# Last graph layer of a four-layer kernel: attention output computed feature-major with 32-column value strips

## The chip, the cores and the metric

One core of a Trainium2 chip runs the whole kernel. The metric is the time of one execution on the device in microseconds. The engines are named as in the profile: PE (TensorE, matrix products), PEld (its weight loads), DVE (VectorE), ACT (ScalarE), POOL (GpSimd), SP (the queue that issues the DMAs here).

## The reference

Input `x` is 64 graphs of 128 nodes with 256 features, `adj` one 128 x 128 matrix. Four layers follow, each `x = x + layer(relu(layernorm(x)), adj)`: graph attention, graph convolution, three steps of a gated graph unit, and multi-head attention, the one that is changed:

```
q, k, v = (x @ Wq + bq), (x @ Wk + bk), (x @ Wv + bv)      # 8 heads of 32
scores = einsum('bqhd,bkhd->bhqk', q, k) / sqrt(32)
scores = scores + (1.0 - adj) * -1e9
attn = softmax(scores, axis=-1)
out = einsum('bhqk,bkhd->bqhd', attn, v).reshape(b, n, d)
return out @ Wo + bo
```

## The kernel before

The 64 graphs stay in SBUF (`x_stream`). They are worked in 16 groups (`G`) of four graphs (`GB`, 512 tokens). Each layer is a block of its own; engines run their own instruction streams, ordered by semaphores alone, and the next block starts when all of them are through. Weights and activations of the projections are split in a high and a low part, so each projection is three products.

Layer 3 (`layer3`, from line 1235) takes two turns a group, `turn(g, e)` with e = 0 and 1, of two graphs each (`UB`); U = 2g + e counts them. In a turn TensorE works on several stages of the pipeline, in an order written out by hand (L1382):

- it turns the output of the turn before to feature-major (`turn_outputs`, 4 transposes into `pT[1]`),
- it transposes the probabilities of this turn, head row by head row (`probabilities`, r = 0 to 3, four transposes each, alternating between the banks `pT[0]` and `pT[1]`),
- between these it computes the scores of the next turn (`scores`, 16 products, two head rows at a time, into the banks `pS[0..3]`) and the output projection of the turn before (`project_outputs`, into `pJ[1]`),
- it attends: for each graph b, `attend` multiplies the transposed probabilities (stationary, 128 x 128) by the values (moving, 33 columns: 32 of the head and a column of ones in `c.v_aug`, which gives the row sum), into `pJ[b]`,
- between the two graphs and after them it turns the next group's tokens and projects its queries and keys (e = 0), or projects its values (e = 1), into the banks `pJ` and `pT[0]`.

A product of plain float32 shows as two records in the trace (two MATMUL and two LDWEIGHTS); one of the split kind (fp32r) and a transpose as one.

For each head row VectorE adds the mask to the scores out of PSUM and takes the row maximum (`mask_and_top`), GpSimd subtracts it (`shift`), and ScalarE takes the exponential into `prob[e]` (two buffers; `logit` has one). ScalarE copies the transposed probabilities to `probT`. VectorE inverts the row sums and scales (`outputs`, 0.42 us for one graph). ScalarE and VectorE copy the turned output as a high and a low part and add `bv` on the way (`take_outputs`). VectorE adds the projected output to `x_stream` (`add_outputs`), and SP stores it.

In layer 0 (`layer0`) the weights of the later layers are loaded, turned and split in its last groups, and TensorE gathers the first group of layer 1 (L380).

Of the kernel before, what the change touches and what calls it, by code (L numbers as in the profile page):

```python
# [100 lines left out]
def prepare(nc, t, c):  # L101

    with ExitStack() as ctx:
# [22 lines left out]
        @block.gpsimd  # L126
        def _(pool):
            pool.memset(c.ident[:], 0.0).then_inc(cleared, 1)
            pool.memset(c.eps[:], EPS).then_inc(cleared, 1)
            pool.memset(c.power[:], -0.5).then_inc(cleared, 1)  # L130
            pool.memset(c.minus[:], -1.0).then_inc(cleared, 1)
            pool.wait_ge(cleared, 1)
            pool.affine_select(out=c.ident[:], in_=c.ident[:], compare_op=ALU.not_equal, fill=1.0,
                               base=0, pattern=[[-1, N]], channel_multiplier=1).then_inc(ident_ready, 1)
            pool.memset(c.v_aug[:], 1.0).then_inc(cleared, 1)
# [82 lines left out]
def layer0(nc, t, c, gth):  # L218
# [5 lines left out]
    with ExitStack() as ctx:  # L224
# [20 lines left out]
        straight_raw = [sb(k, [128, C, D]) for k, _ in straight]  # L245
        biases = 4 + len(b_raw)
# [8 lines left out]
         straight_lo, biases_ready, last_bhw_ready) = map(sem, (  # L255
            'straight_landed', 'gated_landed', 'biases_landed', 'sums_ready', 'turned_ready', 'gated_hi', 'gated_lo',
            'straight_hi', 'straight_lo', 'biases_ready', 'last_bhw_ready'))
# [26 lines left out]
        def _(pe):  # L284
# [88 lines left out]
            turn_weights((4,))  # L373

# [10 lines left out]
        def _(act):  # L385
# [111 lines left out]
            act.mul(c.bq[:], b_raw['bq'][:], float(HD) ** -0.5).then_inc(biases_ready, 1)  # L497
            take_weights((4,))
# [43 lines left out]
        def _(dve):  # L542
# [121 lines left out]
            low_weights((4,))  # L664

# [201 lines left out]
def take_value(act, c, bank, half):  # L867

    return act.activation(c.v_aug[:, 2 * half:2 * half + 2, :, 0:HD].rearrange("p b h d -> p (b h) d"),
                          bank[:].rearrange("p (m d) -> p m d", d=HD), ACT.Copy)  # L870
# [364 lines left out]
def layer3(nc, c, att, out):  # L1235
# [6 lines left out]
    UB = GB // 2  # L1242
    with ExitStack() as ctx:
# [5 lines left out]
        logit = sb("logit", [128, HR, UB * C, N])  # L1249
        prob = [sb(f"prob{e}", [128, HR, UB * C, N]) for e in range(2)]  # L1250
        top = sb("top", [128, HR, UB * C])
        probT = sb("probT", [128, HR, UB * C * N])
        rtotal = sb("rtotal", [128, UB, H])
        o = sb("o", [128, UB, D])
# [3 lines left out]
        pJ = [bank(f"pJ{k}") for k in range(2)]  # L1258
        v_banks = [pT[0], pJ[0]]
# [3 lines left out]
        (biased, s_ready, masked, top_ready, shifted, prob_ready, pt_ready, probT_ready, pv_ready, rtotal_ready,  # L1263
         o_ready, ot_ready, oT_hi_ready, oT_lo_ready, w_ready, x_ready, stored) = (
            ctx.enter_context(nc.semaphore("l3_" + n)) for n in (
                'biased', 's_ready', 'masked', 'top_ready', 'shifted', 'prob_ready', 'pt_ready', 'probT_ready',
                'pv_ready', 'rtotal_ready', 'o_ready', 'ot_ready', 'oT_hi_ready', 'oT_lo_ready', 'w_ready', 'x_ready',
                'stored'))
# [3 lines left out]
        def over_turns(eng, turn):  # L1272

            turn(0, 0)
            turn(0, 1)
            with eng.Fori(1, G - 1) as g:  # L1276
                turn(g, 0)
                turn(g, 1)
            turn(G - 1, 0)
            turn(G - 1, 1)  # L1280

        def coming(g, e):

            return (g, 1) if e == 0 else (g + 1, 0) if exists(g + 1) else None

        @block.tensor
        def _(pe):
            def turn_tokens(g):

                pe.wait_ge(normed, g * GB + GB)  # L1290

                need(pe, probT_ready, (2 * g - 1) * HR)
                for k in range(C):
                    for b in range(GB):
                        last = pe.transpose(pT[k][:, b * N:b * N + N], xn[:, b, k * 128:k * 128 + 128], c.ident[:])  # L1295
                    last.then_inc(t_ready, 1)

            def project(weight, ready, left, count):
                for co in range(C):
                    need(pe, left, count + co + 1)  # L1300
                    project_feature(pe, pJ[co], weight, hT, co).then_inc(ready, 1)

            def queries_and_keys(g):
                pe.wait_ge(hT_hi_ready, g * C + C)
                pe.wait_ge(hT_lo_ready, g * C + C)
                project(c.wq, q_ready, o_ready, (g - 1) * 2 * UB)
                project(c.wk, k_ready, qT_ready, g * C)

            def values(g, half):

                if half == 0:
                    pe.wait_ge(probT_ready, (2 * g - 1) * HR + 3)
                else:
                    pe.wait_ge(o_ready, (2 * g - 1) * UB + 1)
                for b in (2 * half, 2 * half + 1):
                    last = project_values(pe, v_banks[half], c.wv, hT, b)
                last.then_inc(v_ready, 1)

            def scores(g, e, first):

# [4 lines left out]
                need(pe, masked, (U - 1) * HR + first + 2)  # L1325

                for b in range(UB):
                    for k in range(C):
                        for r in (first, first + 1):
                            cols = slice((e * UB + b) * N, (e * UB + b) * N + N)  # L1330
                            at = (b * C + k) * N
                            last = pe.matmul(pS[r][:, at:at + N], qT[r * HD:r * HD + HD, k, cols],  # L1332
                                             kT[r * HD:r * HD + HD, k, cols], start=True, stop=True)
                            if b * C + k == UB * C - 1:
                                last.then_inc(s_ready, 1)

            def turn_outputs(U):


                pe.wait_ge(o_ready, (U + 1) * UB)  # L1340
                for k in range(C):
                    for b in range(UB):
                        last = pe.transpose(pT[1][:, (k * UB + b) * N:(k * UB + b) * N + N],  # L1343
                                            o[:, b, k * 128:k * 128 + 128], c.ident[:])
                last.then_inc(ot_ready, 1)

            def project_outputs(U):
                pe.wait_ge(oT_hi_ready, U * C + C)
                pe.wait_ge(oT_lo_ready, U * C + C)
                for b in range(UB):  # L1350
                    todo = [(k, wi, mi) for k in range(C) for wi, mi in ((0, 0), (0, 1), (1, 0))]
                    for n, (k, wi, mi) in enumerate(todo):
                        last = pe.matmul(pJ[1][:, b * D:b * D + D], oT[mi][:, k, b * N:b * N + N], c.wo[wi][:, k, :],  # L1353
# [3 lines left out]
            def probabilities(g, e, heads):  # L1357

                U = 2 * g + e
                for r in heads:  # L1360
                    pe.wait_ge(prob_ready, U * HR + r + 1)
                    if r == 1:
                        need(pe, oT_lo_ready, U * C)
                    if r >= 2:
                        pe.wait_ge(probT_ready, U * HR + r - 1)
                    for m in range(UB * C):
                        last = pe.transpose(pT[r % 2][:, m * N:m * N + N], prob[e][:, r, m, :], c.ident[:])  # L1367
                    last.then_inc(pt_ready, 1)

            def attend(g, e, b):  # L1370

                U = 2 * g + e
                for r in range(HR):
                    if b == 0:
                        pe.wait_ge(probT_ready, U * HR + r + 1)
                    for k in range(C):
                        at, m = (k * HR + r) * (HD + 1), b * C + k
                        last = pe.matmul(pJ[b][:, at:at + HD + 1], probT[:, r, m * N:m * N + N],  # L1378
                                         c.v_aug[:, e * UB + b, k * HR + r, :], start=True, stop=True)
                last.then_inc(pv_ready, 1)  # L1380

            def turn(g, e):  # L1382
                U = 2 * g + e
                nxt = coming(g, e)
                later = not isinstance(g, int) or U > 0
                if later:
                    turn_outputs(U - 1)
                if e == 0:
                    pe.wait_ge(v_taken, g * 2 + 1)
                probabilities(g, e, (0,))  # L1390

                if nxt:
                    scores(*nxt, 0)
                if e == 0:
                    pe.wait_ge(v_taken, g * 2 + 2)
                if later:
                    project_outputs(U - 1)
                probabilities(g, e, (1,))
                if nxt:
                    scores(*nxt, 2)  # L1400
                probabilities(g, e, (2, 3))
                attend(g, e, 0)
                if exists(g + 1):
                    if e == 0:
                        turn_tokens(g + 1)
                    else:
                        values(g + 1, 0)
                need(pe, x_ready, U)
                attend(g, e, 1)
                if exists(g + 1):  # L1410
                    if e == 0:
                        queries_and_keys(g + 1)
                    else:
                        values(g + 1, 1)

            scores(0, 0, 0)
            scores(0, 0, 2)
            over_turns(pe, turn)
            turn_outputs(2 * G - 1)
# [3 lines left out]
        def _(act):  # L1423
            def take_tokens(g):
                for k in range(C):
# [209 lines left out]
```

## Time and profile before

| | |
|---|---|
| three runs | 1602.9, 1604.1, 1602.16 us (median 1602.9) |
| profiled execution, span from the first to the last instruction | 1600.6 us, 2.3 us under the median |
| mean granted TensorE clock | 0.979 |
| layer 3, 1107.9 to 1600.6 | 492.7 us |
| PE busy over the span | 1528.0 us (95%) |
| DVE, ACT, POOL busy over the span | 1055.5 (66%), 930.6 (58%), 426.5 us (27%) |
| between 1136 and 1578: PE, DVE, ACT, POOL busy | 97%, 59%, 51%, 35% |

Times in the trace count from the first instruction. A record of TensorE lasts longer than its place in the stream, as products are pipelined; how fast a stage goes is read from the starts of the stages.

### The profile page before, as it was taken

Reading aid. Unit: us, or ns where it says so; the run is one execution under the profiler, and the core shown is the slowest. Engines: PE = TensorE matmul, PEld = TensorE weight load, DVE = VectorE, ACT = ScalarE, POOL = GpSimd, SP = SyncE. Lnnn points to the kernel's source line nnn. Section 1 sums busy time; section 2 is a strip of 40 time slices with the busy share of each in tenths; the row PEclk is TensorE's granted clock in tenths of the full one; section 3 lists DMA queues with packets and bytes.
Section 4 is the critical chain, followed back from the end, with each engine's and each line's share of the span. In section 5 each row is a group of like instructions: output and inputs, shape, how many; then the busy total and the mean of one; then the engine's idle time right before and its main releaser. Section 6 shows DMA issues by size and latency. Waiting matters only on the chain. (4 is left out here: it accounts for less than half of the span.)

```text
span 1600.6 us, 27599 instructions
## 1 busy us (share of the span) xinstructions
PE 1528.0 (95%) x9557; PEld 1311.3 (82%) x9557; DVE 1055.5 (66%) x2076; ACT 930.6 (58%) x1732; POOL 426.5 (27%) x463
## 2 busy tenths in 40 slices
PE   5999879999999999999999999998999999999997
PEld 3666679788888888888888888887989889889887
DVE  3899989656757567575675756757556655655653
ACT  4888856556656565565655656554454555545543
POOL 2699968200001000010000100002233333333331
PEclk9999989999999999999999999998899999999998
DMA  9000000000000000000000000000000000000000
GB/s 307 11 1 0 0 1 0 1 1 1 1 0 0 0 0 0 0 0 0 0 0 0 0 0 0 1 0 1 14 14 20 20 13 20 20 13 20 20 13 27
DMA packets 23083, 21.59 MB, mean 13 GB/s; under 512 B 3328, under 2 KB 22144, under 8 KB 23040
## 3 DMA queue, kind: packets, MB, share of 16 engines
q1 hardware_dynamic: 23040, 21.05, 4.1%
q8 instruction: 23, 0.38, 0.1%
q14 instruction: 20, 0.16, 0.0%
HBM read 12.66 MB, written 8.39 MB: 13 GB/s over the span
## 5 line engine op out<-in xcount | busy, mean ns | idle before, releaser
L198 POOL TENSOR_TENSOR l_ve<-l_mv,eps 128x4 f32<-128x4 f32 x32 | 16.0, 500 | 778.5 <-DVE l_mv L190 778.5
L1484 POOL TENSOR_TENSOR l_logit<-l_logit,l_top 128x512 f32<-128x512 f32 x128 | 130.6, 1042 | 302.0 <-DVE l_top L1531 302.0
L1163 DVE TENSOR_TENSOR l_aT_lo<-l_pT,l_aT_hi 128x512 fp32r<-128x512 f32 x94 | 63.6, 690 | 123.9 <-ACT l_aT_hi L1078 123.9
L1461 ACT ACTIVATE l_probT<-l_pT 128x512 f32<-128x512 f32 x128 | 73.3, 598 | 120.3 <-PE l_pT L1367 120.2
L1378 PE MATMUL l_pJ<-v_aug,l_probT 128*128 128x33 f32 x1024 | 122.8, 276 | 0.0
L1378 PEld LDWEIGHTS l_pJ<-v_aug,l_probT 128*128 128x128 f32 x1024 | 122.7, 196 | 0.0
L1548 DVE SCALAR_TENSOR_TENSOR l_oT_lo<-l_pT,bv,l_oT_hi 128x256 fp32r<-128x256 f32 x64 | 28.0, 479 | 137.3 <-ACT l_oT_hi L1445 137.3
L1171 DVE TENSOR_TENSOR l_d<-l_hv,l_hT 128x1024 f32<-128x1024 f32 x48 | 58.9, 1227 | 75.3 <-ACT l_hv L1086 74.8
L1086 ACT ACTIVATE l_hv<-l_pH,bh 128x512 f32<-128x512 f32 x96 | 66.2, 690 | 68.7 <-PE l_pH L945 68.7
L1092 ACT ACTIVATE l_hT_hi<-l_hT 128x512 fp32r<-128x512 f32 x64 | 39.6, 633 | 103.3 <-DVE l_hT L1179 103.3
L985 PEld LDWEIGHTS l_pT<-adjT,l_nat 128*128 128x128 f32 x752 | 90.1, 192 | 5.3 <-issue 2.7
L985 PE MATMUL l_pT<-adjT,l_nat 128*128 128x128 f32 x752 | 91.8, 275 | 0.0
L1078 ACT ACTIVATE l_aT_hi<-l_pT 128x512 fp32r<-128x512 f32 x94 | 54.2, 592 | 62.6 <-PE l_pT L985 62.6
L1524 DVE TENSOR_TENSOR l_logit<-l_pS,mask 128x512 f32<-128x512 f32 x128 | 82.2, 684 | 10.8 <-PE l_pS L1332 10.2
L1452 ACT ACTIVATE l_prob<-l_logit 128x512 f32<-128x512 f32 x128 | 77.2, 631 | 18.9 <-POOL l_logit L1484 17.7
L1112 ACT ACTIVATE l_r<-l_pR,br 128x512 f32<-128x512 f32 x96 | 62.1, 680 | 37.0 <-PE l_pR L945 35.6
L1531 DVE TENSOR_REDUCE l_top<-l_logit 128x4 f32<-128x512 f32 x128 | 81.2, 676 | 0.0
L1332 PE MATMUL l_pS<-l_kT,l_qT 32*128 32x128 f32 x1024 | 76.9, 292 | 4.0 <-PEq L886 2.7
L945 PE MATMUL l_pR<-l_hT_hi,u3T_hi 128*128 128x512 f32 x192 | 76.1, 397 | 3.9 <-PEq L687 3.9
L945 PE MATMUL l_pH<-l_rh_hi,u5T_hi 128*128 128x512 f32 x192 | 79.6, 415 | 0.0
L1200 DVE TENSOR_TENSOR l_rh<-l_r,l_hT 128x512 f32<-128x512 f32 x96 | 63.2, 686 | 24.6 <-ACT l_r L1112 24.6
L945 PE MATMUL l_pH<-l_aT_hi,w5T_hi 128*128 128x512 f32 x192 | 79.2, 413 | 0.0
(252 smaller groups left out, 4617.7 us busy)
## 6 DMA issues: line engine op xcount, KB each, us to landing
x_stream<-in_x SPq DMA_DIRECT2D x16, 512.0 KB, 8.5
out<-x_stream SPq DMA_DIRECT2D x32, 256.0 KB, 2.1
l_raw_w<-in_L_gnn_w_w SPq DMA_DIRECT2D x3, 512.0 KB, 8.6
l_raw_u<-in_L_gnn_u_w SPq DMA_DIRECT2D x2, 256.0 KB, 8.9
a_bc<-in_L_gnn_a SPq DMA_DIRECT2D x1, 256.0 KB, 4.4
W<-in_L_gnn_W SPq DMA_DIRECT2D x1, 256.0 KB, 5.4
l_L_gnn_Wq<-in_L_gnn_Wq SPq DMA_DIRECT2D x1, 256.0 KB, 8.8
l_L_gnn_Wk<-in_L_gnn_Wk SPq DMA_DIRECT2D x1, 256.0 KB, 8.4
```

The source lines that it names most:

```text
L945: ins = pe.matmul(out[:], weight[wi][:, k, co * 128:co * 128 + 128], moving[mi][:, k, :], start=first and n == 0, stop=last and n == len(t ...
L985: last = pe.matmul(pT[k][:, b * N:b * N + N], nat[:, b, k * 128:k * 128 + 128], c.adjT[:], start=True, stop=True)
L1086: act.activation(hv[:, co, :], pH[co][:], ACT.Tanh, bias=c.bh[:, co:co + 1]).then_inc(hv_tanh, 1)
L1163: dve.tensor_tensor(aT[1][:, k, :], pT[k][:], aT[0][:, k, :].bitcast(F32), ALU.subtract).then_inc(a_lo_ready, 1)
L1200: dve.tensor_tensor(rh[:, co, :], r[:, co, :], hT[q][:, co, :], ALU.mult).then_inc(rh_ready, 1)
L1332: last = pe.matmul(pS[r][:, at:at + N], qT[r * HD:r * HD + HD, k, cols], kT[r * HD:r * HD + HD, k, cols], start=True, stop=True)
L1378: last = pe.matmul(pJ[b][:, at:at + HD + 1], probT[:, r, m * N:m * N + N], c.v_aug[:, e * UB + b, k * HR + r, :], start=True, stop=True)
L1452: act.activation(flat(prob[e][:, r]), flat(logit[:, r]), ACT.Exp).then_inc(prob_ready, 1)
L1461: act.activation(probT[:, r, :], pT[r % 2][:], ACT.Copy).then_inc(probT_ready, 1)
L1484: pool.tensor_tensor(logit[:, r], logit[:, r], bcast(top[:, r], N), ALU.subtract).then_inc(shifted, 1)
L1524: dve.tensor_tensor(logit[:, r], pS[r][:].rearrange("p (m n) -> p m n", n=N), bcast_mid(c.mask[:], UB * C), ALU.add).then_inc(masked, 1)
L1531: dve.tensor_reduce(top[:, r], logit[:, r], AX.X, ALU.max).then_inc(top_ready, 1)
```

## The change

Attention is computed with the values as the stationary side, one strip of 32 columns for each head, and the transposed probabilities as the moving side (128 columns). The four heads of a strip row go to four 32-partition strips of one bank `pO`, so the output comes out feature-major, for the whole turn in one bank, and the output transposes go. The column of ones goes too: VectorE sums the rows of the probabilities (`totals`), ScalarE repeats the inverses to 32 columns for each head (`wide`), TensorE transposes that (`spread_totals`), ScalarE copies it to SBUF (`spread`), and VectorE multiplies `pO` by it. The low part of the output is subtracted by GpSimd (`low_outputs`). `bv` is left out of it; `bv @ Wo` is computed once in layer 0 and added to `bias3`. Tokens, queries, keys and values are projected into the score banks `pS`, after the masks have read them and before the next scores; the tokens of a group are turned a turn earlier than before, at the end of the odd turn, and the output projection has a bank of its own.

Diff, cut to its core:

```diff
# layer 0
+            pe.wait_ge(straight_landed, len(straight) * 16)
+            pe.wait_ge(bv_wide_ready, C)
+            pe.wait_ge(gated_lo, 3)
+            for k in range(C):
+                last = pe.matmul(pW[0][:, 0:D], bv_wide[:, k, :], straight_raw[3][:, k, :], start=(k == 0),
+                                 stop=(k == C - 1))
+            last.then_inc(bv_out_ready, 1)
...
             act.mul(c.bq[:], b_raw['bq'][:], float(HD) ** -0.5).then_inc(biases_ready, 1)
+            for k in range(C):
+                act.activation(bv_wide[:, k, :], c.ident[:], ACT.Identity, scale=0.0, bias=c.bv[:, k:k + 1]
+                               ).then_inc(bv_wide_ready, 1)
...
             low_weights((4,))
+            dve.wait_ge(biases_landed, biases * 16)
+            dve.wait_ge(bv_out_ready, 1)
+            dve.tensor_tensor(c.bias3[:], pW[0][:, 0:D], c.bias3[:], ALU.add).then_inc(bias3_ready, 1)
# layer 3, TensorE
+            def queries_and_keys(g):
+                pe.wait_ge(hT_hi_ready, g * C + C)
+                pe.wait_ge(hT_lo_ready, g * C + C)
+                for co in range(C):
+                    pe.wait_ge(masked, (2 * g - 1) * HR + co + 1)
+                    project_feature(pe, pS[co], c.wq, hT, co).then_inc(q_ready, 1)
+                for co in range(C):
+                    pe.wait_ge(masked, (2 * g - 1) * HR + co + 3)
+                    project_feature(pe, pS[2 + co], c.wk, hT, co).then_inc(k_ready, 1)
...
+            def scores(g, e):
                 U = 2 * g + e
                 pe.wait_ge(qT_ready, g * C + C)
                 pe.wait_ge(kT_ready, g * C + C)
+                if e:
+                    pe.wait_ge(v_taken, g * 2 + 2)
+                    if exists(g + 1):
+                        pe.wait_ge(hT_hi_ready, (g + 1) * C + C)
+                        pe.wait_ge(hT_lo_ready, (g + 1) * C + C)
+                for first in (0, 2):
...
+            def attend(g, e):
+                pe.wait_ge(v_taken, g * 2 + 1 + e)
+                pe.wait_ge(probT_ready, U * HR + HR)
+                need(pe, o_ready, U)
+                for b in range(UB):
                     for k in range(C):
+                        at, m = (k * UB + b) * N, b * C + k
+                        for r in range(HR):
+                            head = (k * HR + r) * HD
+                            last = pe.matmul(pO[r * HD:r * HD + HD, at:at + N],
+                                             c.v[:, e * UB + b, head:head + HD], probT[:, r, m * N:m * N + N],
+                                             start=True, stop=True)
+            def spread_totals(U):
+                pe.wait_ge(wide_ready, U + 1)
+                for b in range(UB):
+                    for k in range(C):
+                        at, m = (k * UB + b) * N, b * C + k
+                        last = pe.transpose(pT[0][:, at:at + N], wide[:, m].rearrange("p r d -> p (r d)"), c.ident[:])
...
             def turn(g, e):
+                probabilities(U, e, (0, 1))
                 if nxt:
+                    scores(*nxt)
+                probabilities(U, e, (2, 3))
+                if not isinstance(g, int) or U > 0:
+                    project_outputs(U - 1)
+                attend(g, e)
+                spread_totals(U)
+                if e == 0 and exists(g + 1):
+                    queries_and_keys(g + 1)
+                elif exists(g + 1):
+                    values(g + 1)
+                    if exists(g + 2):
+                        turn_tokens(g + 2)
# ScalarE
             def turn(g, e):
+                take_probabilities(U)
+                widen_totals(U)
                 if nxt:
+                    exponentials(U + 1, 1 - e, range(3))
+                take_spread(U)
+                if nxt:
+                    exponentials(U + 1, 1 - e, (3,))
                 if e == 0 and exists(g + 1):
+                    take_queries(g + 1)
+                elif exists(g + 1):
+                    take_values(g + 1, 0)
+                take_outputs(U)
+                if e == 0 and exists(g + 1):
+                    take_keys(g + 1)
+                elif exists(g + 1):
+                    take_values(g + 1, 1)
+                    if exists(g + 2):
+                        take_tokens(g + 2)
# GpSimd
             def turn(g, e):
                 if nxt:
+                    shift(U + 1)
+                low_outputs(U)
                 if e == 0 and exists(g + 1):
                     bias(g + 1)
# VectorE
             def turn(g, e):
                 if nxt:
+                    mask(U + 1, 0)
+                    mask(U + 1, 1)
+                    maxima(U + 1, 0)
+                    maxima(U + 1, 1)
+                    mask(U + 1, 2)
+                if not isinstance(g, int) or U > 0:
                     add_outputs(U - 1, (U - 1) * UB, g if e else g - 1)
                 if nxt:
+                    mask(U + 1, 3)
+                    maxima(U + 1, 2)
+                    maxima(U + 1, 3)
+                if e == 0 and exists(g + 2):
+                    norm(g + 2)
+                scale_outputs(U)
+                if nxt:
+                    totals(U + 1, 1 - e)
+                if e and exists(g + 2):
+                    take_tokens(g + 2)
+            norm(1)
+            mask(0, 0)
...
+            take_tokens(1)
+            totals(0, 0)
             over_turns(dve, turn)
```

## Rows read from the trace of the kernel before

**Rows 1.** Chain of waits, one group of layer 3: start us, us, what.
```profile
1281.40 5.79 PE l_pJ L845 x24
...
1289.69 1.65 PE l_pJ L1353 x12
...
1291.78 1.09 PE l_pS L1332 x16
1292.87 1.02 PE l_pT L1367 x8
1293.89 1.71 PE l_pJ L1378 x16
1295.60 1.50 PE l_pT L854 x12
...
1308.54 0.91 PE l_pT L1295 x8
...
1311.20 0.95 PE l_pJ L845 x3
```

**Rows 2.** Timeline of an odd turn: start us, us, engine, line, operation, tiles, [idle before].
```profile
1288.14 1.16 PE L1332 MATMUL l_pS<-l_kT,l_qT 32*128 32x128 f32 x16
...
1289.56 1.29 DVE L1524 TENSOR_TENSOR l_logit<-l_pS,mask 128x512 f32<-128x512 f32 x2
1290.77 1.27 DVE L1531 TENSOR_REDUCE l_top<-l_logit 128x4 f32<-128x512 f32 x2
...
1291.53 2.04 POOL L1484 TENSOR_TENSOR l_logit<-l_logit,l_top 128x512 f32<-128x512 f32 x2 [8.26 <-DVE l_top L1531]
1291.71 1.16 PE L1332 MATMUL l_pS<-l_kT,l_qT 32*128 32x128 f32 x16
...
1291.95 0.68 DVE L1555 TENSOR_TENSOR x_stream<-l_pJ,x_stream 128x512 f32 x1
...
1292.99 1.29 DVE L1524 TENSOR_TENSOR l_logit<-l_pS,mask 128x512 f32<-128x512 f32 x2 [0.35 <-PE l_pS L1332]
```

**Rows 3.** Timeline, layer 0: a product with two rows.
```profile
80.48 1.15 PE L307 MATMUL y<-l_rows_b,l_rows_a 2*128 2x128 f32 x8
```

**Rows 4.** Groups by shape: count, busy us, mean ns; exponential (layer 3), split (layer 0).
```profile
L1452 ACT ACTIVATE l_prob<-l_logit 128x512 f32<-128x512 f32 x97 | 58.6, 632 | 10.4 <-POOL l_logit L1484 9.3
L514 POOL TENSOR_TENSOR wo_lo<-l_L_gnn_Wo,wo_hi 128x512 fp32r<-128x512 f32 x1 | 1.3, 1267 | 0.0
```

**Rows 5.** PE in stretches: from:to, us, busy (count), granted clock, DMA share, GB/s.
```profile
196.00:198.00 2.00, 2.00 (x8) 0.65 0.00 0
198.00:200.00 2.00, 1.65 (x7) 0.50 0.00 0
200.00:202.00 2.00, 1.78 (x16) 1.00 0.02 4
1136.00:1578.00 442.00, 427.27 (x3695) 1.00 0.05 18
1578.00:1580.00 2.00, 1.24 (x9) 0.75 0.00 0
...
1584.00:1586.00 2.00, 2.00 (x12) 0.54 0.00 0
```

**Rows 6.** Timeline: the two pauses ahead of those stretches.
```profile
195.52 0.48 PE L331 MATMUL l_pO<-l_hw,l_probT 128*128 128x256 f32 x1 [2.35 <-ACT l_probT L423]
1579.28 0.48 PE L1343 MATMUL l_pT<-ident,l_o 128*128 128x128 f32 x1 [0.76 <-DVE l_o L1541]
```

**Rows 7.** Timeline: scores of group 1 and of group 15, last addition.
```profile
1138.93 0.38 PE L1332 MATMUL l_pS<-l_kT,l_qT 32*128 32x128 f32 x2
1556.35 0.38 PE L1332 MATMUL l_pS<-l_kT,l_qT 32*128 32x128 f32 x2
1597.20 0.69 DVE L1555 TENSOR_TENSOR x_stream<-l_pJ,x_stream 128x512 f32<-128x512 f32 x1 [3.08 <-PE l_pJ L1353]
```

**Rows 8.** Timeline, end of layer 0.
```profile
204.58 0.66 DVE L594 TENSOR_TENSOR w5T_lo<-l_pW,w5T_hi 128x512 fp32r<-128x512 f32 x1
211.97 0.20 POOL L203 TENSOR_TENSOR nmr<-l_out_neg,rstd 128x4 f32<-128x4 f32 x1
```

More of the change, by code:

```diff
@@ L1242, in layer3 @@
     UB = GB // 2
+    M = UB * C
     with ExitStack() as ctx:
@@ L1275, in over_turns, with token_banks @@
             turn(0, 1)
-            with eng.Fori(1, G - 1) as g:
+            with eng.Fori(1, G - 2) as g:
                 turn(g, 0)
                 turn(g, 1)
-            turn(G - 1, 0)
-            turn(G - 1, 1)
+            for g in (G - 2, G - 1):
+                turn(g, 0)
+                turn(g, 1)
         def coming(g, e):
             return (g, 1) if e == 0 else (g + 1, 0) if exists(g + 1) else None
+        def token_banks(g):
+            return pT if isinstance(g, int) and g == 1 else pS[2:]
         @block.tensor
@@ L1290, in turn_tokens @@
                 pe.wait_ge(normed, g * GB + GB)
-                need(pe, probT_ready, (2 * g - 1) * HR)
+                banks = token_banks(g)
                 for k in range(C):
+                    if banks is not pT:
+                        pe.wait_ge(masked, (2 * g - 2) * HR + 3 + k)
                     for b in range(GB):
-                        last = pe.transpose(pT[k][:, b * N:b * N + N], xn[:, b, k * 128:k * 128 + 128], c.ident[:])
+                        last = pe.transpose(banks[k][:, b * N:b * N + N], xn[:, b, k * 128:k * 128 + 128], c.ident[:])
                     last.then_inc(t_ready, 1)
[L1298 to L1301, printed above, removed]
             def queries_and_keys(g):
@@ L1305, in queries_and_keys, with values @@
                 pe.wait_ge(hT_lo_ready, g * C + C)
[L1306 to L1319, printed above, removed]
+                for co in range(C):
[4 more added lines that the diff above has]
+                    project_feature(pe, pS[2 + co], c.wk, hT, co).then_inc(k_ready, 1)
+            def values(g):
+                for half in range(2):
+                    pe.wait_ge(masked, 2 * g * HR + half + 1)
+                    for b in (2 * half, 2 * half + 1):
+                        last = project_values(pe, pS[half], c.wv, hT, b)
+                    last.then_inc(v_ready, 1)
+            def scores(g, e):
                 U = 2 * g + e
@@ L1324, in scores @@
                 pe.wait_ge(kT_ready, g * C + C)
[L1325 to L1335, printed above, removed]
@@ new lines, in probabilities @@
+            def probabilities(U, p, heads):
+                for r in heads:
+                    pe.wait_ge(prob_ready, U * HR + r + 1)
+                    if r == 0:
+                        need(pe, spread_ready, U)
+                    else:
+                        need(pe, probT_ready, (U - 1) * HR + 4 if r == 1 else U * HR + r - 1)
+                    for m in range(M):
+                        last = pe.transpose(pT[r % 2][:, m * N:m * N + N], prob[p][:, r, m, :], c.ident[:])
+                    last.then_inc(pt_ready, 1)
@@ L1498, in _ @@
             bias(0)
-            shift(0, 0)
+            shift(0)
             over_turns(pool, turn)
@@ new lines, in maxima, with totals @@
+            def maxima(U, r):
+                dve.wait_ge(masked, U * HR + r + 1)
+                dve.tensor_reduce(top[:, r], logit[:, r], AX.X, ALU.max).then_inc(top_ready, 1)
+            def totals(U, p):
+                for r in range(HR):
+                    dve.wait_ge(prob_ready, U * HR + r + 1)
+                    dve.tensor_reduce(total[:, r], prob[p][:, r], AX.X, ALU.add).then_inc(total_ready, 1)
+                dve.wait_ge(total_ready, U * HR + HR)
+                need(dve, wide_ready, U)
+                dve.reciprocal(rtotal[:], total[:]).then_inc(rtotal_ready, 1)
```

247 lines of the change are left out of this document (94 added, 153 removed).

## The prediction

> **What bounds the kernel now.** I read the page's busy shares first, then the chain of waits, then the timeline of one group of layer 3, then the stretches with the granted clock. The whole change lies in layer 3, apart from a few instructions in layer 0. Layer 3 runs 16 groups of four graphs, two turns each. In the chain of waits [rows 1] nearly every piece is TensorE's, and the same piece (24 projection matmuls, L845) comes again after 1311.20 - 1281.40 = 29.80 us. So TensorE's issue order sets the period. What is not TensorE's in a group is about 1.3 us: ScalarE's and VectorE's copies of the turned output, for which the output projection waits twice. The pieces to carry on, in us: projections of queries and keys 5.79, output projection 1.65 (1.60 without its lead), 16 score records 1.09, 8 transposes 1.02, attention of one graph 1.71, one half of the values 1.50, token transposes 0.91 [rows 1].
>
> Attention costs 1.71 for 16 records of 33 columns, 107 ns each [rows 1]; a record with 128 columns costs no less: 8 records of the two-row product take 1.15, of which the last one's tail is about 0.3 [rows 3]. So it is the 128-column stationary load that is paid for there, and not the 33 columns.
>
> **The change, part by part.** *Attention.* Two times 1.71 a turn go. In place stand 32 records, each a 32-column stationary strip against 128 moving columns. No row shows column strips. One after another at 107 ns they cost 32 x 0.107 + 0.2 = 3.6. The score products lie in two row strips at a time and issue 16 records in 1.16, against 8 records in 1.15 where all use the same rows [rows 2, 3]: 54 ns a record, which gives 32 x 0.054 + 0.2 = 1.9. Four at a time would give 1.1. I take 1.9, the pace of the nearest row, and keep 1.1 and 3.6.
>
> The scores' row shows that strips run side by side; the Trainium skill (TensorE: Matmul & The Clock Gate, Measured speedup vs the span model) gives 2.38 times for three column strips, which would make the 3.6 about 1.5, an estimate from that page; the sum below would be some 6 us lower by it.
>
> *Output.* The four transposes of the output (0.44) are replaced by four transposes of the spread totals (0.44): nothing. The waits of the output projection (about 0.5 each) go, since its input is now copied on ScalarE and split on GpSimd (1.27 [rows 4]) at the end of the turn before, over 3 us ahead of it.
>
> *TensorE alone.* A group would be 2 x (1.96 scores + 1.02 + 1.02 + 1.60 + 1.9 + 0.44) + 5.79 + 2.97 + 0.91 = 25.6.
>
> *The new wait.* Projections and token transposes now land in the score banks, so the scores of every second turn wait until the values and the next group's tokens have left them. VectorE takes the tokens last in its queue, after the row sums. I walk the odd turn (e=1) from the start of its scores. First mask at 1.28; two masks 1.21 and two maxima 1.18 [rows 2] make 3.67; third mask 4.27; the addition waits for the output projection (1.96 + 1.02 + 1.60 = 4.6) and ends at 5.3; fourth mask 5.9. GpSimd's third shift starts 0.76 after the maximum does and takes 1.02 [rows 2]: 7.7. Exponential 0.63 [rows 4]: 8.3. ScalarE's copy of the spread totals, about the same: 8.9. Scaling, like the addition's 0.68 [rows 2]: 9.6. Four row sums at the maxima's 0.59: 12.0. Reciprocal, 0.3: 12.3. Two token steps, like masks 0.60 and 0.69: 13.6. The next scores start at 13.7. TensorE has 1.96 + 1.02 + 1.60 + 1.9 + 0.44 + 2.97 + 0.91 + 1.02 = 11.8 to do in that time. So it stands still for 1.9 us, in front of the scores, with everything of its queue behind them.
>
> The even turn is TensorE's: 1.96 + 1.02 + 1.60 + 1.9 + 0.44 + 5.79 = 12.7, then 0.95 from the end of the key matmuls to the scores (1287.19 to 1288.14 [rows 1, 2]): 13.7. ScalarE's queue (fourth exponential 9.5, two queries, the output, two keys) allows 13.0 at best. GpSimd has 13 of 27 us in a group, VectorE about 20: neither is full. Period 27.4; with 1.1 for the attention 26.7; with 3.6 it is 15.4 + 14.2 = 29.6, as the spread totals then come 0.5 later.
>
> Here the trace leads: the odd turn's 13.7 against TensorE's 11.8. It agrees with the Trainium skill (TensorEngine Tiling, PSUM Bottleneck), by which packing the array moves the limit to the engines that empty PSUM; without it the sum would go by 25.6 and come out some 25 us lower.
>
> *The clock.* From 1136 to 1578 the granted clock is 1.00, 2.4 GHz [rows 5]. Where TensorE paused it fell to 0.50 (1.2 GHz): after the 2.35 us ahead of 195.52 it was down from about 196.6 to 200.0, and at 1579, within the 0.76 us ahead of 1579.28 that followed the last but one attention, until about 1585.8 [rows 5, 6]. Here the pause is 1.9 us behind 1.9 us of nothing but transposes: between those two. At half clock TensorE loses half of the time: 1.7 or 3.4 us. I charge the mean, 2.6, in every second group: 1.3. Bounds: nothing, and 3.4 in every group. Period 28.7.
>
> *Start and end.* Between the scores of groups 1 and 15 lie 1556.35 - 1138.93 = 14 x 29.8 us [rows 7]. Ahead of it the new order puts the second group's norm, eight mask and maximum steps and its token steps before the first transposes (about 2.4 + 4.8 + 1.3 = 8.5 us after the start at 1107.9, against 5.8 now), but the first turn's attention at half clock is shorter (2 x 1.9 against 2 x 3.4) and it has fewer waits: -2, bounds -5 and +3. Behind it, now 1597.20 + 0.69 - 1556.35 = 41.5: the new last turns are 11.4 (the values' copies) + 11.7 to the output projection + 9.2 for projection, attention, spread, scaling, split, projection, addition = 32.3 at full clock, 36.9 with those TensorE pieces at half: -5, bounds -9 and -3.
>
> *Layer 0.* Two small copies on ScalarE, 4 records of 256 columns on TensorE (behind the weight split that ends at 205.24) and one addition on VectorE are hidden: the layer ends with GpSimd's last norm factors at 212.17 [rows 8], and TensorE, with 1.8 us more and 3.8 us of gathering at half clock, is through by 210.9. Without that cover they cost at most 2. The dropped memset is off any chain.
>
> **Sum.** 14 x (28.7 - 29.8) = -15.4; -2 - 5 = -7; the profiled span 1600.6 becomes 1578. The runs' median, 1602.9, is 2.3 over the span: 1580.5.
>
> **The rivals.**
> *The clock holds.* For it: 1.9 us is shorter than the 2.35 that is known to bring it down. Against it: the transposes ahead of the pause, and 0.76 us sufficed at 1579. Then 14 x (27.4 - 29.8) - 7 = -40.6: 1562; with four strips at a time 14 x 3.1 + 7 = 50: 1552.
> *The clock falls in every group and stays down as from 1579 (slower).* The place is the scores of the even turn; the even turn is TensorE's own, so each lost us is a us of the period. 27.4 + 3.4 = 30.8: +14 - 7 = +7: 1610. Three times the shorter stretch would be 5.1: 32.5, 1634. It decides from a loss of 2.4 + 0.5 = 2.9 us a group on. Against it: the output projection comes 3 us after the scores start, and at 1582 to 1585 it was followed by the full clock.
> *The strips don't run side by side.* 3.6 us of attention: 29.6, the pause shrinks to 0.7 and the clock holds: 14 x -0.2 - 4 = -7: 1596. Against it: the scores.
>
> **How the numbers follow.** Forecast (period 27.7 to 29.5) 0.45, its own range 1565 to 1593; clock holds 0.27; slower rival 0.18; no overlap 0.10. I predict 1581 us. The range leaves out the worst of the slower rival and the best of the holding clock: 1553 to 1612. 0.2% is 3.2 us, about what a measurement of this kernel can tell from no change: faster 0.75 (forecast, held clock, half of the third), same 0.08, slower 0.17.
>
> **What would show it.** Attention near 1.9 us a turn (1.1, 3.6 for the others). TensorE idle about 2 us ahead of the scores of each second turn, released by VectorE's token step, and no other wait over 0.5. A group of 27 to 29.5 us. A granted clock under 1.00 in about half of the groups, just after those pauses. It is wrong if another wait appears (the output projection behind GpSimd's split, the projections behind late masks), or if the clock is down for most of a group.

## The result, and the profile after

The changed kernel takes 1556.8 us (median of four runs, 1555.2 to 1558.7) against 1603.0 us (four runs on the same chip): a ratio of 0.972, 95% interval 0.970 to 0.973, 46 us less. The time lies inside the range on record; the gain is a little more than twice the 22 us of the forecast. The profiled execution took 1555.2 us, 2.1 over its span of 1553.1.

Two lines of the page: busy time, share and count for each engine; and the granted clock in 40 slices of the span, in tenths.

```profile
PE 1451.7 (93%) x9561; PEld 1220.8 (79%) x9561; DVE 1110.9 (72%) x2077; ACT 946.5 (61%) x1766; POOL 467.1 (30%) x494
PEclk9999979999999999999999999999889999999999
```

TensorE lost 76 us of work, VectorE gained 55. Now one group of layer 3 in the timeline (start us, us, engine, line, operation, tiles; in brackets idle time ahead and its releaser). The scores at 1236.86 and 1262.31 are those of an even turn, at 1249.06 those of an odd one, with the prediction's naming.

```profile
1236.86 1.72 PE L1353 MATMUL l_pS<-l_kT,l_qT 32*128 32x128 f32 x32 [2.91 <-DVE l_hT_lo L1553]
1238.52 1.09 PE L1367 MATMUL l_pT<-ident,l_prob 128*128 128x128 f32 x8
1239.36 0.36 PE L1378 MATMUL l_pW<-wo_hi,l_oT_hi 128*128 128x256 f32 x1
...
1240.97 1.08 PE L1393 MATMUL l_pO<-l_probT,v 128*32 128x128 f32 x32
1241.98 0.66 PE L1404 MATMUL l_pT<-ident,l_wide 128*128 128x128 f32 x4
...
1248.07 1.04 PE L1367 MATMUL l_pT<-ident,l_prob 128*128 128x128 f32 x8
1249.06 1.72 PE L1353 MATMUL l_pS<-l_kT,l_qT 32*128 32x128 f32 x32
...
1257.72 0.69 DVE L1581 TENSOR_TENSOR l_o<-l_pO,l_spread 128x512 f32<-128x512 f32 x1 [1.77 <-issue]
1258.33 2.45 DVE L1570 TENSOR_REDUCE l_total<-l_prob 128x4 f32<-128x512 f32 x4
1260.99 1.22 DVE L1553 SCALAR_TENSOR_TENSOR l_hT_lo<-l_pS,l_hT_hi 128x512 fp32r<-128x512 f32 x2
1262.31 2.44 PE L1353 MATMUL l_pS<-l_kT,l_qT 32*128 32x128 f32 x32 [2.91 <-DVE l_hT_lo L1553]
```

Attention [rows 1: 1.71 for one graph] takes 1241.98 - 1240.97 = 1.01 us for two graphs. The output projection has lost its waits. In front of the scores of each even turn TensorE stands still for 2.91 us, until VectorE has split the tokens, which it does behind the four row sums. The same turns in stretches (us, busy time of PE, PEld, DVE, ACT, POOL, then granted clock, DMA share, GB/s) show what follows the pause:

```profile
1236.86:1249.06 12.20, 12.20 (x121) 10.42 (x121) 10.89 (x18) 7.59 (x14) 5.52 (x6) 1.00 0.06 21
1249.06:1262.31 13.25, 10.34 (x129) 9.68 (x129) 10.25 (x18) 8.82 (x17) 7.57 (x6) 1.00 0.06 20
1262.31:1276.09 13.78, 13.78 (x120) 11.90 (x121) 10.89 (x18) 7.47 (x14) 5.51 (x6) 0.88 0.06 19
...
1142.75:1517.94 375.19, 334.52 (x3474) 299.61 (x3473) 293.72 (x500) 228.91 (x421) 182.38 (x155) 0.95 0.06 20
```

The even turn takes 12.20 at a clock of 1.00 and 13.78 where it fell behind the pause (0.88). Of the 14 groups between the scores of group 1 (1142.75) and of group 15 (1517.94), 12 are of the second kind and two of the first. The mean period is 375.19 / 14 = 26.80, with 25.45 for a group whose clock held.

The rest is in rows outside the groups: the boundaries of the layers and the last addition,

```profile
209.97 0.20 POOL L202 TENSOR_TENSOR nmr<-l_out_neg,rstd 128x4 f32<-128x4 f32 x1
210.51 4.70 POOL L760 TENSOR_TENSOR x_stream<-x_stream,bias 128x1024 f32<-128x1024 f32 x2 [0.34 <-SPq L702]
1115.78 2.64 PE L1353 MATMUL l_pS<-l_kT,l_qT 32*128 32x128 f32 x32 [2.67 <-PEq L900]
1549.65 0.69 DVE L1587 TENSOR_TENSOR x_stream<-l_pW,x_stream 128x512 f32<-128x512 f32 x1 [5.04 <-PE l_pW L1378]
```

and products of layer 2, whose code did not change. First the kernel before, then the changed one:

```profile
603.17 0.39 PE L945 MATMUL l_pZ<-l_aT_hi,w3T_hi 128*128 128x512 f32 x1
603.39 0.39 PE L945 MATMUL l_pZ<-l_aT_lo,w3T_hi 128*128 128x512 f32 x1
603.62 0.39 PE L945 MATMUL l_pZ<-l_aT_hi,w3T_lo 128*128 128x512 f32 x1
603.86 0.39 PE L945 MATMUL l_pZ<-l_aT_hi,w3T_hi 128*128 128x512 f32 x1
```

```profile
603.78 0.39 PE L959 MATMUL l_pZ<-l_aT_hi,w3T_hi 128*128 128x512 f32 x1
604.01 0.39 PE L959 MATMUL l_pZ<-l_aT_lo,w3T_hi 128*128 128x512 f32 x1
604.25 0.39 PE L959 MATMUL l_pZ<-l_aT_hi,w3T_lo 128*128 128x512 f32 x1
604.48 0.39 PE L959 MATMUL l_pZ<-l_aT_hi,w3T_hi 128*128 128x512 f32 x1
```

Three products take 0.69 us before and 0.70 after; over all of layers 1 and 2 the median distance between the starts of two such products is 229 and 233 ns. It looks like nothing, but there are 2904 such products, and 2904 x 4 ns is 11.6 us: from GpSimd's first step of layer 1 to the first scores of layer 3 it is 1107.90 - 212.51 = 895.4 before and 1115.78 - 210.51 = 905.3 after. So the spans differ by:

| part | forecast, us | measured, us |
|---|---|---|
| layer 0 | 0 | 210.51 - 212.51 = -2.0 |
| layers 1 and 2 | 0 (no step) | 905.3 - 895.4 = +9.9 |
| layer 3, scores of group 0 to those of group 1 | -2 | 26.97 - 31.03 = -4.1 |
| 14 periods | -15.4 | 375.2 - 417.4 = -42.2 |
| scores of group 15 to the end | -5 | 35.1 - 44.3 = -9.1 |
| span | -22 | -47.5 |

### The profile page after: what moved, and what is told of

Same layout as the page of the kernel before. It is cut to its first block and busy times, and to the rows that moved or that the text cites. A ratio compares the mean times of both kernels' runs of the same rounds, so it can differ in the third digit from the quotient of the medians.

```text
span 1553.1 us, 27770 instructions
## 1 busy us (share of the span) xinstructions
PE 1451.7 (93%) x9561; PEld 1220.8 (79%) x9561; DVE 1110.9 (72%) x2077; ACT 946.5 (61%) x1766; POOL 467.1 (30%) x494
## 5 line engine op out<-in xcount | busy, mean ns | idle before, releaser
L197 POOL TENSOR_TENSOR l_ve<-l_mv,eps 128x4 f32<-128x4 f32 x32 | 6.5, 203 | 787.8 <-DVE l_mv L189 787.8
L1353 PE MATMUL l_pS<-l_kT,l_qT 32*128 32x128 f32 x1024 | 61.1, 301 | 44.5 <-DVE l_hT_lo L1553 40.7
L1353 PEld LDWEIGHTS l_pS<-l_kT,l_qT 32*128 32x128 f32 x1024 | 54.7, 201 | 50.6 <-issue 50.6
L1367 PE MATMUL l_pT<-ident,l_prob 128*128 128x128 f32 x512 | 79.7, 306 | 7.6 <-DVE l_hT_lo L1553 4.0
L1220 DVE TENSOR_TENSOR l_rh_lo<-l_rh,l_rh_hi 128x512 fp32r<-128x512 f32 x96 | 61.9, 687 | 24.8 <-ACT l_rh_hi L1132 24.8
```

What stands on the lines that cost most here:

```text
L1367: last = pe.transpose(pT[r % 2][:, m * N:m * N + N], prob[p][:, r, m, :], c.ident[:])
```

## The experiments

Twelve kernels ran. Edits are shown shortened. The questions: how much of the attention is overlap of strips; what the pause costs, and what of it the clock; why two untouched layers became slower; and which kernel follows from that. "Period" is the mean of the 14 groups.

**Strips in pairs.** In `attend`:

```diff
-  for b: for k: for r in range(HR):
+  for pair in ((0, 1), (2, 3)): for b: for k: for r in pair:
```

> The changed kernel with the attention products in another order: strips 0 and 1 for all graphs and halves, then strips 2 and 3, so that at most two strips can be at work side by side, as in the scores. Theory (attention was mis-sized since four strips run at once): 32 records take 1.7 to 1.9 us instead of 1.01, the pace of the scores' rows (1.66 for 32). The even turn, TensorE's own, grows by 0.7 to 0.9; the odd turn, which waits on VectorE, does not, as the spread totals are turned by 1255.3 and ScalarE copies them at 1257.05. 15 groups: +10 to +14 us, 1567 to 1571. Rival 1 (the 32-column load is cheap by itself and the order does not matter): 1.0 us, 1557. Rival 2 (the first strip pair can't overlap with the second at all and loads stall): 3.6 us, near 1590.

Measured: 1568.3 us (ratio to before 0.979, 0.977 to 0.982), period 27.70. The timeline has the 32 records and the transposes behind them:

```profile
1229.82 1.54 PE L1393 MATMUL l_pO<-l_probT,v 128*32 128x128 f32 x32
1231.30 0.66 PE L1404 MATMUL l_pT<-ident,l_wide 128*128 128x128 f32 x4
```

1.48 us instead of 1.01; the odd turn stays at 13.26. The theory held for the strips, with pairs somewhat quicker than the scores' pace. That the time met its 1567 to 1571 is in part luck: of the 0.90 us by which the period grew, 0.47 is the longer attention (the even turn with a fall of the clock is 14.23, against 13.76). The rest is the clock, which fell in all 14 groups and for longer in two of them (28.99 and 29.13 us).

**One strip after another.** The same, with r outermost.

> The changed kernel with the attention products sorted by strip: eight products into strip 0, then eight into strip 1 and so on, so that hardly two strips are at work side by side. Theory (overlap of strips is what makes attention cheap): 32 records take 3.4 to 3.7 us, the 107 ns a record of the kernel before, the even turn grows by 2.4 to 2.7 and the odd turn by at most 0.4 (ScalarE's copy of the spread totals then comes last): 1593 to 1602. Rival (a column strip is only cheap because its load is 32 columns): 1557 to 1568.

Measured: 1566.1 us (0.979, 0.977 to 0.981), period 27.27.

```profile
1231.77 2.46 PE L1393 MATMUL l_pO<-l_probT,v 128*32 128x128 f32 x32
1234.16 0.66 PE L1404 MATMUL l_pT<-ident,l_wide 128*128 128x128 f32 x4
```

2.39 us, 75 ns a record on the mean: neither 3.4 to 3.7 nor 1.0. The starts of the single records in the three traces tell why. In each order they fall into four series of eight, which are read here as the four strips, with about 109 ns from one record of a series to its next. In the changed kernel the four series start within 20 ns of each other; in pairs the second two start 475 ns behind the first; here each starts 467 ns behind the one before, when that is half through, so that two strips are at work most of the time. So a record that loads 32 columns is no cheaper in its strip than the 107 ns of the kernel before [rows 1], and overlap is what makes attention cheap. The theory was right in this, and its time was missed because this order still lets neighbouring strips overlap. The even turn with a held clock is 13.57, that is 12.20 + 1.38, all of it on the path. That this kernel is no slower than the pairs comes from the clock in the profiled executions: its pause is 1.5 us, and the clock fell behind it in 4 of 14 groups, against all 14 behind the 2.45 us of the pairs' kernel.

**TensorE busy in the pause.** Ten products of 512 columns that nobody reads, ahead of the wait:

```diff
 if e:
     pe.wait_ge(v_taken, g * 2 + 2)
+    need(pe, o_ready, U - 1)
+    for _ in range(10):
+        pe.matmul(pO[:], c.wq[0][:, 0, 0:128], c.wq[0][:] as 512 columns, start=True, stop=True)
     wait for hT_hi and hT_lo of the next group
```

> The changed kernel with ten extra products of 128 x 512 columns in the pause ahead of the scores (2.3 us of 2.91), into the attention's bank, whose content is not used at that time. Theory (in 12 of 14 groups the clock falls behind the pause, and this costs 27.03 - 25.45 = 1.58 us a group): with TensorE at work the granted clock stays at 1.00, each period is 25.4 to 25.6, and the time falls by 12 x 1.5 = 18 to 19 us: 1538. Rival (the fall has another cause than the pause, or the two short periods are shorter for another reason): the falls stay and the time is 1557 to 1560.

Measured: 1538.2 us (0.961, 0.958 to 0.964). From the scores of group 1 to those of group 15:

```profile
1140.69:1497.36 356.67, 349.95 (x3613) 306.26 (x3613) 293.39 (x501) 229.63 (x421) 183.04 (x155) 1.00 0.06 21
```

The clock is 1.00 throughout, the period 25.48 in every group, as the changed kernel has it where its clock held. So the falls cost 14 x (26.80 - 25.48) = 18.5 us, and the pause causes them.

**One wait moved.** The values lay in banks `pS[0]` and `pS[1]`, the tokens in `pS[2]` and `pS[3]`; only the second half of the scores needs the latter.

```diff
   if e: wait for v_taken (values)
-  if e: wait for hT_hi, hT_lo (tokens)
   for first in (0, 2):
+      if e and first: wait for hT_hi, hT_lo (tokens)
```

> The changed kernel with one wait moved: the scores that wait for the next group's tokens wait only ahead of their second half (head rows 2 and 3, whose banks hold the tokens), not ahead of the first (whose banks held the values). Theory (the pause of 2.91 us is VectorE's token step alone): the first 16 records run at once behind the transposes, in the pause, and 2.1 us of idle remain ahead of the second 16; the even turn falls by 0.8, the odd turn stays at 13.26: 15 x 0.8 = 12 us less, 1545. If the clock then holds in all groups, the 12 falls of 1.58 us each go too, and it is 1526. Rival (the values' copy on ScalarE, also awaited, ends no earlier than the tokens): nothing moves, 1557.

Measured: 1545.2 us (0.965, 0.963 to 0.968), period 26.09. The waits of TensorE over twelve groups (total us, times, longest):

```profile
PE l_pS L1353 <- DVE l_hT_lo L1553: 16.7, 12, 1.4
PE l_pS L1353 <- ACT v L884: 5.7, 12, 0.5
```

Of 2.91 us of pause 1.9 are left, now in two pieces. The clock still fell in 9 of the 14 groups. That the time is the theory's 1545 is in part luck: a group whose clock held takes 25.0, only 0.4 less than the 25.45 of the changed kernel where 0.8 was expected. This gives about 6 of the 10 us saved in the 14 groups, and the rest comes from fewer falls.

**The place of the tiles.** The values' tile lost its columns of ones: 4096 instead of 4224 bytes a partition. All tiles allocated later, those of layers 1 and 2 among them, moved down by 128 bytes, from 96 to 224 modulo 256; the weights lie ahead of it and did not move. The pad undoes that:

```diff
 c.v = sb("v", [128, GB, D])
+c.pad = sb("pad", [128, 32])
```

> The changed kernel with 32 unused floats (128 bytes a partition) behind the values' tile, so that every tile that is allocated later, those of layers 1 and 2 among them, lies where it lay in the kernel before; no instruction differs. In the trace of the changed kernel the split products of 512 columns in layers 1 and 2, whose code did not change, start 233 ns apart, against 229 ns before, and the two layers take 905.3 us against 895.4. Theory: the pace hangs on where the tiles lie. Then the products are back at 229 ns, layers 1 and 2 at about 895.5, and the time falls by 9.9 us and about 1 more in layer 3 (24 such products a group): 1546 us. Rival: the pace is that of the program's length or of the execution; then 233 ns stay and the time is 1557.

Measured: 1549.5 us (0.967, 0.964 to 0.971; four runs from 1543.1 to 1554.5). Layers 1 and 2 take 893.5 us, with products 229 ns apart:

```profile
602.86 0.39 PE L959 MATMUL l_pH<-l_aT_lo,w5T_hi 128*128 128x512 f32 x1
603.09 0.39 PE L959 MATMUL l_pH<-l_aT_hi,w5T_lo 128*128 128x512 f32 x1
603.32 0.39 PE L959 MATMUL l_pH<-l_aT_hi,w5T_hi 128*128 128x512 f32 x1
603.55 0.39 PE L959 MATMUL l_pH<-l_aT_lo,w5T_hi 128*128 128x512 f32 x1
```

But layer 3 gave 14 x (27.25 - 26.80) = 6.3 us back, at a lower clock:

```profile
1129.23:1510.77 381.54, 339.54 (x3473) 306.58 (x3473) 293.69 (x500) 229.24 (x421) 182.25 (x155) 0.92 0.06 19
```

So the pace theory held for the two layers and missed the time, as the falls came to lie otherwise: in the profiled execution the clock fell in all 14 groups, and for longer in four of them (28.1 us). Two kernels take that apart. With pad and busy pause together:

> Both of the first edits: the 128 unused bytes behind the values, and the ten extra products in the pause. The pad alone brought layers 1 and 2 back to 229 ns a product, but layer 3 lost 6.4 us by falls of the clock that came to lie otherwise (period 27.25 against 26.80). Theory (pace by place, and clock by the pause, are separate): with the clock held in layer 3 the 10 us of the pad are seen whole: 1538.2 - 10 - 1 = 1527, the period 25.4. Rival (the tiles of layer 3 are themselves slower at the other place): the period stays at 27 with a clock of 1.00, 1549.

Measured: 1526.5 us (0.952, 0.950 to 0.954), period 25.40: 11.7 us under the busy pause alone. And the same pad in the kernel *before*, which puts its tiles to the bad place:

> The kernel before with 128 unused bytes behind its values' tile, which puts the tiles of layers 1 and 2 where they lie in the changed kernel, modulo 256 bytes; no instruction differs. Theory (the pace of the 512-column products hangs on the place): they start 233 ns apart, layers 1 and 2 take 10 us longer, 1612 to 1613. Rival (the place matters only together with the changed kernel's code): 1602.

Measured: 1614.5 us (1.008, 1.006 to 1.009), slower by 12.3 us, with the pace of the changed kernel:

```profile
603.08 0.39 PE L945 MATMUL l_pR<-l_aT_hi,w4T_hi 128*128 128x512 f32 x1
603.31 0.39 PE L945 MATMUL l_pR<-l_aT_lo,w4T_hi 128*128 128x512 f32 x1
603.54 0.39 PE L945 MATMUL l_pR<-l_aT_hi,w4T_lo 128*128 128x512 f32 x1
603.78 0.39 PE L945 MATMUL l_pR<-l_hT_hi,u3T_hi 128*128 128x512 f32 x1
```

**Queues reordered.** With pad and moved wait:

```diff
 # VectorE
-  mask 0, 1; max 0, 1; mask 2; add_outputs; mask 3; max 2, 3
+  mask 0, 1; max 0, 1; mask 2, 3; max 2, 3; add_outputs
-  odd turn: totals 0, 1, 2, 3; reciprocal; take_tokens
+  odd turn: totals 0, 1; take_tokens; totals 2, 3; reciprocal
 # ScalarE, odd turn
-  exp 0, 1, 2; spread; exp 3; values 0; outputs; values 1; tokens
+  exp 0, 1; values 0; exp 2; spread; exp 3; values 1; tokens; outputs
```

> Pad and moved wait together, and the queues of the odd turn in another order: VectorE adds the output behind the last maximum, and takes the tokens ahead of the last two row sums; ScalarE takes each half of the values and the tokens as early as it can, ahead of its copy of the output. Theory (the odd turn is VectorE's and ScalarE's chain of 13.26 us, TensorE has only 10.34 us of work in it): the chain loses the addition's 0.7 and 1.2 of row sums, 11.4 to 12; the even turn, less the first half of the scores, is 11.4. Period 22.8 to 23.5 while the clock holds, the time 1549 - 14 x 3.7 to 4.4 = 1487 to 1498; with a fall of 1.6 in every group 1510 to 1520. Rival (another engine, GpSimd's shifts or ScalarE, sets the chain): the period stays near 25 to 26.5, 1530 to 1540.

Measured: 1502.5 us (0.938, 0.936 to 0.939), the best kernel of the study, 54 us under the changed one. Period 23.79: the order of the queues was a limit, as the theory said, but its 22.8 to 23.5 and 1487 to 1498 were missed by a little. A stretch of 14 groups, and the rows around one pause:

```profile
1133.97:1467.08 333.11, 321.06 (x3473) 286.09 (x3473) 287.75 (x500) 228.32 (x421) 181.56 (x155) 1.00 0.07 22
...
1309.48 0.69 DVE L1588 TENSOR_TENSOR l_o<-l_pO,l_spread 128x512 f32<-128x512 f32 x1 [2.27 <-issue]
1312.79 1.16 PE L1353 MATMUL l_pS<-l_kT,l_qT 32*128 32x128 f32 x16 [0.84 <-DVE l_hT_lo L1558]
1313.78 0.25 DVE L1580 RECIPROCAL l_rtotal<-l_total 128x16 f32<-128x16 f32 x1
1325.57 0.69 DVE L1564 TENSOR_TENSOR l_logit<-l_pS,mask 128x512 f32<-128x512 f32 x1 [0.42 <-PE l_pS L1353]
```

The pause is down to 0.84 us, and behind that the clock stayed at 1.00 in all 14 groups without any extra work. Four extra products in it:

> The kernel just before with four extra products of 512 columns (0.93 us, content not used) in what is left of the pause, between the two halves of the scores. Theory: the rest of the pause is 0.8 to 1 us, so the extra work costs at most 0.1 a group and holds the clock at 1.00: 1487 to 1500. Rival (the shorter pause alone no longer brings the clock down): equal to the kernel without them within 3 us, or up to 3 us slower.

Measured: 1508.1 us (0.941, 0.940 to 0.943), period 23.95: the rival holds for the clock, but the extra work costs 5.6 us where it allowed 3: 0.16 a group, and 4.2 us between the scores of group 0 and those of group 1 (30.74 against 26.57).

**One row sum fewer ahead of the tokens** (`take_tokens` behind total 0):

> The reordered kernel (1502.5, period 23.82, 0.84 us of pause left ahead of the second half of the scores) with VectorE's token steps one place earlier, behind the first row sum instead of the second. ScalarE's copy of the first tokens is through at 1310.84, the sum that now stands ahead of VectorE's steps ends at 1310.7. Theory (VectorE's queue is still what is late): the second half of the scores starts 0.6 to 0.7 earlier and the period is 23.1 to 23.3: 14 x 0.6 = 8 to 9 us less, 1494. Rival (the even turn's VectorE chain takes it back): 1500 to 1503.

Measured: 1507.1 us (0.943, 0.940 to 0.945), period 24.00. The theory fell, and the time lies above the rival's 1500 to 1503 too. TensorE's waits for VectorE shrank (6.4 us in all against 11.0), but from its scaling to its reciprocal VectorE takes 1311.68 - 1307.14 = 4.54 us against 1313.78 - 1309.48 = 4.30, 0.15 of it a wait for ScalarE's copy. The period grew by the same 0.2; that VectorE's chain sets it is read from this and not tested:

```profile
1307.14 0.69 DVE L1588 TENSOR_TENSOR l_o<-l_pO,l_spread 128x512 f32<-128x512 f32 x1 [2.26 <-issue]
...
1308.57 1.29 DVE L1558 SCALAR_TENSOR_TENSOR l_hT_lo<-l_pS,l_hT_hi 128x512 fp32r<-128x512 f32 x2 [0.15 <-ACT l_hT_hi L1438]
...
1311.68 0.26 DVE L1580 RECIPROCAL l_rtotal<-l_total 128x16 f32<-128x16 f32 x1
```

**Two more places.** The same kernel with a pad of 8 words, and the reordered one with 48:

> The same kernel with 32 unused bytes behind the values in place of 128: the tiles of layers 1 and 2 then start at 0 modulo 256 bytes, where they start at 96 in the kernel before (229 ns a product) and at 224 in the changed one (233 ns). Theory A (a tile that starts at such a boundary is read no slower than either): 225 to 229 ns, 0 to 10 us less than with 128 bytes. Theory B (only the one place, 96, is good, or the pace goes by the distance from the weights' tiles): 233 ns and 10 us more.

> The reordered kernel (1502.5, with the tiles of layers 1 and 2 at 96 modulo 256 bytes) with 192 unused bytes behind the values in place of 128: the tiles start at 160. Of the three places tried, 96 gave products of 512 columns 229 ns apart, 224 gave 233 and 0 gave 235. Theory A (only one place in the four is good): 233 to 236 ns and 1513 to 1516. Theory B (0 and 224, next to the boundary, are the bad ones): 229 ns and 1502 to 1503.

Measured: 1516.6 us (0.948, 0.945 to 0.950) and 1511.3 us (0.943, 0.941 to 0.946), 9.5 and 8.8 us more than with the pad of 32 words. Theory B held for the first, and for the second theory A, with a pace and a time just under its ranges. Over the fourteen kernels:

| start of the tiles, modulo 256 | 512-column products, ns | layers 1 and 2, us |
|---|---|---|
| 96: before, and five kernels with the pad of 32 words | 229 | 892.4 to 895.4 |
| 224: the changed kernel, four without a pad, before with a pad | 233 | 904.9 to 907.2 |
| 0 | 235 | 905.9 |
| 160 | 232 | 905.1 |

## Why the prediction was right or wrong

**The bound now, and the sign: right.** TensorE's order set the period, and taking work off it made the kernel faster.

**Attention at 1.9 us: the step that failed.** The prediction took the score products' pace of two strips and put the case of four at a time at its lower bound, 1.1. Measured 1.01: four strips do run side by side. Its price of a record that has no other strip beside it was right (107 ns against 109 in one strip), and so was the way from there to its lower bound; what failed is the choice of two strips at a time, from the scores, for a case with four. In the even turn, TensorE's own, 0.9 of the 1.5 us between 13.7 and 12.20 are this. The rest are smaller pieces taken too long: scores 1.66 instead of 1.96, transposes 0.84 instead of 1.02.
The Trainium skill (TensorE: Matmul & The Clock Gate, LDWEIGHTS (loading the stationary operand)) says that the time of a load goes with the columns of the stationary side; the loads in the traces go that way (median 110 ns with 32 columns in the changed kernel, 192 with 128 in the kernel before), but in its strip a record comes no faster for it. The figure that the prediction did weigh, 2.38 times for three column strips (the same page, Measured speedup vs the span model), pointed the right way: four strips side by side take 1.01 us where 32 x 0.109 + 0.2 = 3.7 is an estimate for none, 3.7 times as much.

**The new wait: right in place and cause, and longer.** VectorE's token step holds the scores of every even turn. The chain came out at 13.26 instead of 13.7; TensorE had 10.34 of work in it instead of 11.8, and so stands still for 2.9 instead of 1.9 us. What the prediction had seen, that a shorter attention only helps the even turn, is what the runs show: with 1.48 and 2.39 us of attention the odd turn stays at 13.26.

**The clock: right in sum by luck.** It charged 2.6 us in every second group, 1.3 a group; measured are 1.58 in 12 of 14, 1.35 a group. A fall cost about the 1.7 us of its shorter stretch and not the mean, and there were nearly twice as many as it charged. With the clock held the period is 25.45 against a forecast of 27.4: that is the miss, 14 x 1.95 = 27 us, of which the attention is 0.9 a group, the other pieces of the even turn 0.6 and the odd turn's chain 0.44. The rival that the clock holds was wrong for this kernel, and the slower rival, 3.4 or more in every group, was too.

**No overlap of strips: wrong.** In every order that ran, strips overlapped. Strip by strip, the nearest to this rival, takes 2.39 us and 1566; what a kernel without any overlap would take, here 1596, no run shows.

**Start and end: the right sign, half the size** (-4.1 and -9.1 against -2 and -5; the end lies at its bound).

**Layer 0: hidden, as forecast.** GpSimd's norm factors still end it (209.97) [rows 8]. The 2.0 us by which it is earlier arise in the first 31 us, where nothing but the dropped memset differs (8 records of the two-row product take 1.15 us at 25.34, against 2.07 at 25.61 before), and over the fourteen kernels the start of layer 1 scatters from 208.6 to 214.8.

**Layers 1 and 2: not seen.** The prediction gave the dropped columns of ones no effect beyond the attention. They moved every later tile, for 9.9 us. This second miss has the other sign than the first and hid part of it: without it the time would have been about 1547 (with the pad it is 1549.5), below the range. That the time lies inside the range is luck in this.

## What to carry to other kernels

Price an operation that no row shows by what bounds it (here the pace of one strip, 109 ns, and how many strips are at work at a time), and let a very different neighbour give a bound only. Where a wait on another engine's last step is added, ask which of its banks each waiting instruction needs, and what stands ahead of that step in its queue: the moved wait and the reordered queues were worth another 47 us here (1549.5 to 1502.5), as much as the change; about half of that is the clock that no longer falls, as against the kernel whose clock the extra products hold (1526.5) 24 us are left. When a tile changes size, compare the pace of code that did not change.

## What the runs showed of the hardware

- The same 512-column products ran 229, 232, 233 or 235 ns apart depending on where the tiles of their layer lay; a shift of 128 bytes was worth 11.4 to 11.8 us of some 900 in three pairs of kernels that differ in nothing else. Which operand does it, and why, stays open.
- Records of plain float32 with 32 stationary and 128 moving columns followed each other after 109 ns within a strip, in every order. Over the strips that gave 32 ns a record with four in turn, 46 with pairs, and 75 strip by strip, where each strip still overlapped the next.
- The granted clock fell to its lower level (0.50, 1.2 GHz) in the profiled executions behind a pause of 2.91 us in 12 of 14 groups, of 2.45 in 14 of 14, of 1.9 in two pieces in 9, of 1.5 in 4, and of 0.84 in none; yet in the kernel before it fell within a pause of 0.76 at 1579 [rows 5, 6]. So the length of the pause alone does not decide. TensorE kept busy with unread products held it at 1.00: ten of them in each of 14 groups saved 18.5 us in the changed kernel, and four cost 5.6 where the pause was 0.84.
